# A four-layer graph network: node products of the edge MLP in two steps, mean and variance by one aggregation per tile, and no gather for the tile of padding

### What is the reference?

```python
x = _layernorm(x + _L0_gnn_ref(x, ...))   # graph attention, 4 heads of 32
x = _layernorm(x + _L1_gnn_ref(x, ...))   # edge MLP
x = _layernorm(x + _L2_gnn_ref(x, ...))   # gated relations, 8 of them
x = _layernorm(x + _L3_gnn_ref(x, ...))   # graph attention, 4 heads of 32
```

```python
msg_in = jnp.concatenate([x[row], edge_attr], axis=-1)
h = msg_in @ W1 + b1
h = jax.nn.gelu(_layernorm(h, g1, be1), approximate=False)
msg = h @ W2 + b2
agg = jax.ops.segment_sum(msg, col, num_segments=x.shape[0])
u = jnp.concatenate([x, agg], axis=-1) @ Wu + bu
u = jax.nn.gelu(_layernorm(u, gu, beu), approximate=False)
return u + x
```

### What does the change do?

Three edits are made together.

1. `multiply` of the edge MLP is called twice for a unit, with lags 4 and 5. The first call takes the first two tiles, the second the others. For unit 12, which has two tiles, the second call does nothing. All pieces of the edge MLP that come behind it (`join` to `outer_normalise`) have a lag that is larger by one.
2. `variances` calls `bn_aggr` once per tile, which gives mean and variance in one instruction. One instruction adds epsilon, one takes the reciprocal. The three sums and differences, the square and the two fused steps are gone. `refine` keeps its four instructions.
3. `given` says which tiles of a group are gathered: all but the tile of padding alone. `landed` is the count that the semaphore of a ring slot has reached by then. All four passes use both. The instructions that compute on group 103 still read eight tiles; in the last one they find what the ring held before, and its sums go to the padding node.

```diff
+def given(sh, n):
+    return range(min(T, -(-(sh.E - n * GE) // P)))
+
+def landed(sh, n):
+    return 16 * sum(len(given(sh, k)) for k in range(n % RING, n + 1, RING))
...
 def variances(nc, six, work, m):
...
-    mean2, apart, square, var = (work[:, k, 0:m] for k in range(4))
-    dve.tensor_tensor(mean2, six[:, 0:m, 1], six[:, 0:m, 4], ALU.add)
-    dve.tensor_tensor(apart, six[:, 0:m, 1], six[:, 0:m, 4], ALU.subtract)
-    dve.tensor_tensor(var, six[:, 0:m, 2], six[:, 0:m, 5], ALU.add)
+    pairs = work[:, 0:2, :].rearrange("p a t -> p (a t)").rearrange("p (t a) -> p t a", a=2)
+    square, var = work[:, 2, 0:m], work[:, 3, 0:m]
+    for t in range(m):
+        dve.bn_aggr(pairs[:, t, :], six[:, t, :])
     dve.drain()
-    dve.tensor_tensor(square, apart, apart, ALU.mult)
-    dve.drain()
-    dve.scalar_tensor_tensor(var, square, F / 4.0, var, ALU.mult, ALU.add)
-    dve.drain()
-    dve.tensor_scalar(var, var, 1.0 / F, EPS, ALU.mult, ALU.add)
+    dve.tensor_scalar(var, pairs[:, 0:m, 1], EPS, None, ALU.add)
     dve.drain()
     dve.reciprocal(square, var)
...
-                for t in range(T):
+                for t in given(sh, n):
                     pool.indirect_dma_start(
...
-            def multiply(unit, fast):
-                pe.wait_ge(s.added, unit.after + 1 if fast else sh.NG * sh.NT)
-                pe.wait_ge(s.xt_ready, unit.u + 1)
-                for t in range(unit.tiles):
+            def multiply(unit, fast, part):
+                if part == 0:
+                    pe.wait_ge(s.added, unit.after + 1 if fast else sh.NG * sh.NT)
+                    pe.wait_ge(s.xt_ready, unit.u + 1)
+                split = min(2, unit.tiles)
+                for t in (range(split), range(split, unit.tiles))[part]:
...
-                return [..., (turn_x, 2), (lambda unit: multiply(unit, fast), 4)]
+                return [..., (turn_x, 2), (lambda unit: multiply(unit, fast, 0), 4), (lambda unit: multiply(unit, fast, 1), 5)]
```

The lags of the pieces behind it, of which one line stands for all:

```diff
-            pieces = [(copy_w2t, WEIGHTS_FIRST + 2), (fold_gates, WEIGHTS_FIRST + 3), (join, 5), (inner_factors, 7), (node_affine, 8), (residual, 10), (outer_factors, 12)]
+            pieces = [(copy_w2t, WEIGHTS_FIRST + 2), (fold_gates, WEIGHTS_FIRST + 3), (join, 6), (inner_factors, 8), (node_affine, 9), (residual, 11), (outer_factors, 13)]
```

More of the change, by code:

```diff
@@ L713, in refine @@
     dve = nc.vector
-    mean2, square, var = work[:, 0, 0:m], work[:, 2, 0:m], work[:, 3, 0:m]
+    pairs = work[:, 0:2, :].rearrange("p a t -> p (a t)").rearrange("p (t a) -> p t a", a=2)
+    square, var = work[:, 2, 0:m], work[:, 3, 0:m]
     dve.tensor_tensor(square, scale[:, 0:m], scale[:, 0:m], ALU.mult)
@@ L720, in refine @@
     dve.drain()
-    dve.scalar_tensor_tensor(shift[:, 0:m], mean2, -0.5, scale[:, 0:m], ALU.mult, ALU.mult)
+    dve.scalar_tensor_tensor(shift[:, 0:m], pairs[:, 0:m, 0], -1.0, scale[:, 0:m], ALU.mult, ALU.mult)
 def gat_pass(net, layer):
@@ L897, in logits @@
                 dve.wait_ge(s.adc_gathered, n + 1)
-                dve.wait_ge(s.gathered[n % RING], (n // RING + 1) * 16 * T)
+                dve.wait_ge(s.gathered[n % RING], landed(sh, n))
                 wait(dve, s.weights_ready, n - 1)
@@ L1408, in add_up @@
                 pe.wait_ge(s.onehot, n + 1)
-                pe.wait_ge(s.gathered[n % RING], (n // RING + 1) * 16 * T)
+                pe.wait_ge(s.gathered[n % RING], landed(sh, n))
                 wait(pe, s.added, n - 1)
@@ L1780, in fast @@
             def fast():
-                weave(sh, [(inner_normalise, 8, True), (outer_normalise, 13, True), (square, 0, False), (inner_root, 6, True), (outer_root, 11, True),
-                           (gelu, 1, False), (node_gelu, 9, True), (copy_x, 2, True)])
+                weave(sh, [(inner_normalise, 9, True), (outer_normalise, 14, True), (square, 0, False), (inner_root, 7, True), (outer_root, 12, True),
+                           (gelu, 1, False), (node_gelu, 10, True), (copy_x, 2, True)])
             def slow():
@@ L1848, in multiply @@
                     end = nc.tensor.matmul(pu[:, t, :], net.ones_row[:, :], bu[:, :], start=False, stop=True)
-                end.then_inc(s.node_product, 1)
+                    if t == unit.tiles - 1:
+                        end.then_inc(s.node_product, 1)
             def pieces(fast):
-                return [(make_w2u, WEIGHTS_FIRST + 2), (gate_bias, WEIGHTS_FIRST + 4), (turn_x, 2), (lambda unit: multiply(unit, fast), 4)]
+                return [(make_w2u, WEIGHTS_FIRST + 2), (gate_bias, WEIGHTS_FIRST + 4), (turn_x, 2), (lambda unit: multiply(unit, fast, 0), 4), (lambda unit: multiply(unit, fast, 1), 5)]
             def slow_group(g):
```

### What does the profiler show before the change?

The page is one execution under the profiler, slowest core; times in us unless marked ns, Lnnn a source line. Parts: engine busy times, 40 slices in busy tenths (PEclk is TensorE's granted clock), DMA queues, the critical chain, the costliest instruction groups (busy, mean ns, idle before and its releaser), DMA issues. The chain is left out here.

```text
span 4544.7 us, 52612 instructions
## 1 busy us (share of the span) xinstructions
PE 3035.5 (67%) x15416; PEld 2727.1 (60%) x15416; DVE 2523.8 (56%) x5406; ACT 1302.5 (29%) x3452; POOL 3186.7 (70%) x3346
## 2 busy tenths in 40 slices
PE   5777777776788888888683444444444777777775
PEld 4666666765677777777643433343443677666665
DVE  4555555554798988989681122212213555655655
ACT  1000101101688888888650000000000111111111
POOL 5777777775777777777117777777774777777775
PEclk7666666665899999999795666666655665665665
DMA  6555555553555555555152222222223344444442
GB/s 187 164 170 166 168 172 164 168 173 106 189 169 169 169 168 169 168 169 168 40 228 53 55 55 57 55 55 58 55 55 87 108 117 111 110 117 110 110 112 68
DMA packets 284250, 567.55 MB, mean 125 GB/s; under 512 B 108712, under 2 KB 157098, under 8 KB 283946
## 3 DMA queue, kind: packets, MB, share of 16 engines
q0 software_dynamic: 119808, 280.51, 23.9%
q1 hardware_dynamic: 157082, 278.92, 18.0%
q10 hardware_dynamic: 7056, 4.56, 0.4%
HBM read 466.16 MB, written 97.56 MB: 124 GB/s over the span
## 5 line engine op out<-in xcount | busy, mean ns | idle before, releaser
L841 POOL DMA_INDIRECT rows<-gat_table,src_i x1664 | 1576.0, 947 | 524.0 <-issue 521.9
L1255 POOL DMA_INDIRECT rows<-rel_table,rel_i x832 | 786.9, 946 | 308.2 <-issue 308.2
L1560 POOL DMA_INDIRECT rows<-mlp_table,src_i x832 | 794.2, 955 | 291.2 <-issue 290.0
L1122 PE MATMUL p_adc<-adw,hot_t 128*128 128x8 f32 x3328 | 648.9, 333 | 508.3 <-DVE hot_t L881 507.9
L1122 PEld LDWEIGHTS p_adc<-adw,hot_t 128*128 128x128 f32 x3328 | 635.0, 293 | 571.2 <-DVE hot_t L881 569.3
L1412 PE MATMUL p_sum<-hot,rows 128*128 128x128 f32 x1664 | 381.8, 423 | 617.8 <-issue 591.8
L1130 PE MATMUL p_sum<-rows,hot 128*128 128x133 f32 x3328 | 754.8, 415 | 9.1 <-DVE rows L907 8.8
L1412 PEld LDWEIGHTS p_sum<-hot,rows 128*128 128x128 f32 x1664 | 356.6, 325 | 643.2 <-issue 643.2
L1130 PEld LDWEIGHTS p_sum<-rows,hot 128*128 128x128 f32 x3328 | 708.9, 316 | 11.0 <-DVE rows L907 10.6
L1810 PE MATMUL p_sum<-hot,rows 128*128 128x128 f32 x3328 | 466.4, 307 | 194.0 <-ACT rows L1741 194.0
L1810 PEld LDWEIGHTS p_sum<-hot,rows 128*128 128x128 f32 x3328 | 450.7, 221 | 227.1 <-ACT rows L1741 225.7
(11 more groups left out here) (243 smaller groups left out, 3288.5 us busy)
## 6 DMA issues: line engine op xcount, KB each, us to landing
drow<-in_dst_rows SPq DMA_DIRECT2D x208, 512.0 KB
hot_table<-hot SPq DMA_DIRECT2D x104, 512.0 KB, 3.0
hot<-hot_table SPq DMA_DIRECT2D x104, 512.0 KB
rows<-gat_table,src_i POOLq DMA_INDIRECT x1664
rel_table<-tab SPq DMA_DIRECT2D x49, 512.0 KB
rows<-mlp_table,src_i POOLq DMA_INDIRECT x832
eat<-in_edge_t SPq DMA_DIRECT2D x104, 128.0 KB, 3.9
rows<-rel_table,rel_i POOLq DMA_INDIRECT x832, 2.5
```

Of the source, the lines that this page charges most:

```text
L841: pool.indirect_dma_start(out=rows[:, n % RING, t, :], out_offset=None, in_=net.gat_table[:, :], in_offset=bass.IndirectOffsetOnAxis(ap=ne ...
L1122: end = nc.tensor.matmul(p_adc[k][:, t, 0:2 * H], hot_t[:, k, t * P:(t + 1) * P], adw[:, half, :], start=True, stop=True)
L1255: pool.indirect_dma_start(out=rows[:, n % RING, t, :], out_offset=None, in_=net.rel_table[:, :], in_offset=bass.IndirectOffsetOnAxis(ap=ne ...
L1560: pool.indirect_dma_start(out=rows[:, n % RING, t, :], out_offset=None, in_=net.mlp_table[:, :], in_offset=bass.IndirectOffsetOnAxis(ap=ne ...
```

### How fast was the old version?

| | us |
|---|---|
| median of 3 runs | 4551.34 (4548.8 to 4553.36) |
| time of the profiled execution | 4547.43 |
| its span, first to last instruction | 4544.7 |
| first to last gather of `gat_pass` 0 | 49.5 to 1089.2 |
| of `mlp_pass` | 1128.0 to 2174.6 |
| of `rel_pass` | 2382.2 to 3421.6 |
| of `gat_pass` 1 | 3464.6 to 4505.9 |

### Faster or slower?

Faster: a run takes 0.86% less time than it did.

The changed kernel takes 4511.4 us, the median of 4 runs (4508.73 to 4514.24). The kernel before took 4550.07 on the same chip (4 runs, 4548.31 to 4553.36). The ratio is 0.9914, with a 95% interval of 0.9897 to 0.9931. The forecast was 4513 in a range of 4506 to 4534.

A forecast was written before the change was run, and what follows sets the result against it. POOL's gathers bound three passes; the edge MLP was bound by its slower consumer, 10.38 against 10.08 us a group. Terms 31 + 3.75 + 4 = 39, taken as 38: 4551.3 - 38 = 4513, range 4506 to 4534.

The forecast's parts named there:

- Pace against pace: Edge MLP: consumer at 10.38 us a group falls 31 us behind gathers at 10.08; at 10.01 it stops falling behind.
- The last gather to group 103: End of the edge MLP: `pre` of group 103 some 6 to 11 us behind the last gather instead of 38.
- The halves: Edge MLP split product: 8-behind units' first half free, second waits 1.0 us; 9-behind units wait 2.3, then 1.0 more.
- Waits from 62.4 to 32: Edge MLP: the split cuts DVE's waits for `p_pre` from 62.4 to about 32 us, 0.29 us a group.
- The aggregates: `variances`: `bn_aggr` 0.08 us apart, 1.09 for four tiles with the rest, 0.40 saved; edge MLP 8 us, 0.08 a group.
- the addition 10.38 - 0.29 - 0.08: Edge MLP pace in us a group, less split and aggregates: 10.01, just under the gathers' 10.08.
- The tail of the edge MLP: Edge MLP end: unit 11's third tile stands behind the last `add_up`; with cheaper `variances`, 1 us longer in all.
- The other passes: Attention and relation passes: one gather less, 1.25 us each, 3.75; cheaper `variances` at their ends, 8 x 0.5 = 4.
- The stall only moves: Edge MLP rival: each half waits half as long, waits stay 62.4, pace 10.30, 15 us gained, 4536; chance 15%.
- The aggregate costs 0.2 to 0.3: `variances` rival: at that cost in us a tile nothing is saved there, pace 10.09 to 10.13, 4522 to 4530; chance 15%.
- slower: Rival: `bn_aggr` has a long fixed time, a loss from 0.45 us each, 4613 at 1 us; chance 4%.
- Nothing in the edge MLP: Rival: another wait (ring of 8 groups, loads of `hot`) binds the edge MLP's end; 4543; chance 4%.

The follow-up runs named there:

- set 3: Side by side on one chip against the kernel before (4544.75): the changed kernel 4505.66, the same with the padding gathered 4507.93, the split alone 4526.52.

### Why was the prediction right, and where it was not?

**Pace against pace.** Right. The edge MLP lost 31 us to the gathers, and loses none now. Of the 38.0 us in the span, 32.0 are there.

**The last gather to group 103.** The lag behind it was taken as 6 to 11 us in the list of signs; it is 7.9.

**The halves.** The first half at 8-behind units was to be free: it is, 8.60. The second was to wait 1.0: 0.84. In the 9-behind units the waits of 2.3 and 1.0 answer to steps of 11.9 and 9.6 in the table: 8.6 and 1.0 for `outer_factors` and 2.3, then 8.6 and 1.0.

**Waits from 62.4 to 32.** The number came out (31.3, and 29.9 in the second profile of the same kernel), but by luck, and not as the prediction made it. It put the fall down to the split alone, 0.29 us a group. The split alone leaves 46.7 and 40.1 and gives a body of 1070.4 and 1068.2 us, 14 to 17 less than before: about 0.15 us a group over 103. So this term of the sum was sized twice too large for the split by itself. In set 3's profile of it, two things stand against the prediction's steps. The first half at 8-behind units isn't free: 0.9 to 1.1 us are waited for in each of the five, behind an `add_up` of 5.5 us where 3.8 was taken. And in five steps without a product (from groups 17, 26, 34, 68 and 85) there are new waits of 0.7 to 1.6 us, behind an `add_up` of 5.9 to 6.7 us where the kernel before had 3.7 to 3.8. Together this is 11.6 us, most of what is missing.

**The aggregates.** As an instruction they were right to 0.02 us: 0.077 us apart (0.08 taken), 1.07 for the rest of `variances` (1.09). As a term of the sum, 0.08 a group, they were wrong on both sides: alone worth next to nothing in the edge MLP (body 1.2 us less for 8), and on top of the split 15 us (body 1068.2 to 1053.3). The step that failed is the addition 10.38 - 0.29 - 0.08. It took what PE does in the other steps as fixed, and so put the change of the low clock's cost at nothing. Measured, `add_up` takes 3.7 to 3.8 us, 5.2 to 6.0 or 6.1 to 6.8, and every edit moves some of its 104 calls from one of these to another: over 6 us there are 2 in the kernel before, 10 with the aggregates alone, 5 with the split of set 3 and 4 with both. The two errors nearly cancelled, the split's term too large and the aggregates' beside it too small (together 31.5 us of body or 0.31 a group, for 0.37), and the sum was cut off at the gathers' pace in any case. That the forecast hit is thus in part luck.

One step shows it in the rows: the one of 10.6 in the table for the split, which falls to 9.7 with both. With the split alone DVE waits 1.18 us for `p_pre` there, with both it doesn't. PE's `add_up` in this step, with the split alone and then with both:

```profile
2013.11 6.72 PE L1810 MATMUL p_sum<-hot,rows 128*128 128x128 f32 x32 [3.29 <-ACT rows L1741]
```

```profile
2001.06 5.47 PE L1807 MATMUL p_sum<-hot,rows 128*128 128x128 f32 x32 [3.17 <-ACT rows L1738]
```

Both had idled about as long, and one is 1.25 us dearer, at a granted clock of 0.55 for its length, against 0.69. So in this step the 0.9 are the clock's. Why the clock falls less often, or rises sooner, in the one kernel than in the other stays open; no run sets out to steer it but the one with spare matmuls.

**The tail of the edge MLP.** +1 predicted, +1.9 measured. Third tile and last `add_up` stand as said, but the `add_up` ahead of both was dearer than thought: 6.37 us from its start to the product, where in the kernel before it was 5.31 (2223.45 to 2228.76). PE at the end of the pass in the changed kernel, beside the earlier trace rows:

```profile
2189.19 6.53 PE L1819 MATMUL p_sum<-hot,rows 128*128 128x128 f32 x32 [6.02 <-ACT rows L1750]
2195.56 0.39 PE L1856 MATMUL pu<-wu,xt 128*128 128x128 f32 x2
...
2198.01 3.84 PE L1819 MATMUL p_sum<-hot,rows 128*128 128x128 f32 x32
2201.69 0.39 PE L1856 MATMUL pu<-wu,xt 128*128 128x128 f32 x2
```

`join` of unit 11 starts at 2202.97, 24.98 behind `pre` of group 103. Before it was 2232.60 - 2212.8 = 19.8. Of these 5.2 us the chain of unit 12 keeps 3.0: its `join` starts at 2214.15, 36.2 behind, before 33.2. The prediction had 2.5 there, and the cheaper `variances` bring the rest down to 1.9.

**The other passes.** The attention passes gave 2.8 and 3.4, for 2.3 and 3.3. The relation pass gave 1.1 for 2.3. By the scatter given above only the second attention pass lies outside what unchanged ones take, and no run has shown the padding's term: 1.5 and 2 us in the medians of two sets, both inside their intervals. In the relation pass PE starts its last sum 3.5 us behind the last gather (3.8 before). That it waits for this gather is read from these distances; the row itself names no gather as what ended the wait. But what follows ran at another clock. The end of `rel_pass` in the changed kernel, to set beside the second row:

```profile
3390.30 3.75 PE L1421 MATMUL p_sum<-hot,rows 128*128 128x128 f32 x16 [4.65 <-issue]
3393.85 0.64 PE L1437 MATMUL pu<-ident,acc_t 128*128 128x128 f32 x2
...
3395.98 0.57 PE L1438 MATMUL pu<-lw,xt 128*128 128x128 f32 x2
```

The unit's product takes from 3393.85 to 3396.55, 2.7 us at a granted clock of 0.54. In the kernel before it took 1.5 (3428.68 to 3430.19) at 1.00. That is 1.2 us against the gain.

**The rivals.** *The stall only moves* is what the lags alone do (4543.85, no gain); with the halves it is refuted, and the run with halves and old lags shows that they don't need the shift. *The aggregate costs 0.2 to 0.3* and *slower* fall with 0.077. *Nothing in the edge MLP* falls with the table above. The run with doubled aggregates shows how near the edge the change lies: 6.5 us more of small instructions on DVE, and the pipeline lags by 25.0 us again.

### What carries over to other kernels?

Where a producer issues without a gap and a consumer falls behind it, compare their paces first: the floor is the producer's pace, and everything that the consumer loses above it is on the path. Edits to such a consumer are not to be added up, and not to be thrown away singly. Here the aggregates took 10 us of work off VectorE; alone the body got 1 us shorter, beside the split 15, because each edit also changed how long TensorE ran on its low clock. Try such edits together before dropping one, and count the long and the short calls of the same block in each trace.

When a long block on PE delays what follows it, look first at whether PE idles in front of the instruction ahead of it, for something that the block doesn't need. Putting the block ahead of the waiting instruction cost one line here and gave as much as splitting it (ratio 0.9959, against 0.9965 and 0.9958), and with the two other edits the lowest ratio of the study (0.9898).

### What was not expected of the hardware?

- An idle PE can make the next work dearer, and by an amount that varies. `add_up`, 16 matmuls in the program and 32 in the trace, takes 3.73 to 3.84 us at a granted clock of 1.00. In the kernel before 41 of 104 take 5.2 to 5.5 us at 0.68 to 0.73, and two 6.5 and 6.7 at 0.57 and 0.55. The low part is 0.50, the level of 1.2 GHz; it is how long PE stays there that differs. The time idled doesn't tell the cases apart: 2.2 to 5.6 us ahead of the slow ones, and up to 3.4 ahead of fast ones.
- Eight spare matmuls of 128 x 128 ahead of each of them raised the mean clock from 1300 to 2100 us from 0.93 to 0.98 and changed the time by nothing (ratio 0.9999).
- `bn_aggr` on 6 elements takes 0.15 us and the next starts 0.077 behind it, without waiting for its end. The Trainium skill, "VectorE: DVE Perf Modes", section "The DRAIN you can't avoid", says that the next op does not start until the pipe is empty, and adds that one that is not held starts earlier; by the rows of this case the aggregates behave as the second kind.
